# 3x3 convolutions with one source: the fourth input difference moves from VectorE to GpSimd

### What is the reference?

```python
def _conv(x, w, b, pad, groups=1):
    y = lax.conv_general_dilated(x, w, (1, 1), [(pad, pad), (pad, pad)], dimension_numbers=('NCHW', 'OIHW', 'NCHW'), feature_group_count=groups)
    return y + b[None, :, None, None]
...
hx = _conv(x, p['conv0_w'], p['conv0_b'], 1)
...
residual = _conv(d, p['d0_w'], p['d0_b'], 1)
return x + residual
```

### What was edited?

In convolutions with one source, GpSimd also makes difference 3, as the fourth of a unit, and VectorE makes none; the waits on VectorE's difference fall away there. Convolutions with two sources keep their split.

```diff
@@ -182,7 +182,8 @@
     SLABS, VS = 3, 2
-    by_pool = [(j, s) for j in (1, 2) for s in range(ns)] + [(0, s) for s in range(ns)]
+    alone = ns == 1
+    by_pool = [(j, s) for j in ((1, 2, 0, 3) if alone else (1, 2)) for s in range(ns)] + [(0, s) for s in range(0 if alone else ns)]
     per = len(by_pool)
@@ -227,7 +228,8 @@
                 reach(sp, v_made, (k - SLABS + 1) * per)
-                reach(sp, last_v, (k - SLABS + 1) * ns)
+                if not alone:
+                    reach(sp, last_v, (k - SLABS + 1) * ns)
@@ -270,7 +272,7 @@
                     d0, d1, d2, d3 = entries(k, s)
-                    a, b, op = ((d0, d2, ALU.subtract), (d1, d2, ALU.add), (d2, d1, ALU.subtract))[j]
+                    a, b, op = ((d0, d2, ALU.subtract), (d1, d2, ALU.add), (d2, d1, ALU.subtract), (d3, d1, ALU.subtract))[j]
                     pool.tensor_tensor(diff[k % VS][s][j][:], a, b, op).then_inc(v_made, 1)
@@ -292,7 +294,8 @@
                 pe.wait_ge(v_made, (k + 1) * per)
-                pe.wait_ge(last_v, (k + 1) * ns)
+                if not alone:
+                    pe.wait_ge(last_v, (k + 1) * ns)
@@ -354,7 +357,8 @@
-            last_difference(0)
+            if not alone:
+                last_difference(0)
             dve.wait_ge(w_loaded, 16)
@@ -368,7 +372,7 @@
             for k in range(NU + 1):
-                if there(k + 1):
+                if there(k + 1) and not alone:
                     last_difference(k + 1)
```

### What does the profiler show before the change?

One profiled execution on the slowest core, in us unless ns is written; L12 is line 12 of the kernel. 1 busy time (PEld: TensorE's weight loads), 2 busy tenths in 40 slices (PEclk: granted clock), 3 DMA queues, 4 the chain that ended last, 5 costly groups with the idle time before them and its releaser, 6 DMA issues. The chain is left out here.

```text
span 7336.9 us, 87989 instructions
## 1 busy us (share of the span) xinstructions
PE 5212.0 (71%) x29814; PEld 1849.8 (25%) x30006; DVE 5287.3 (72%) x5867; ACT 4292.9 (59%) x4546; POOL 3933.6 (54%) x1456
## 2 busy tenths in 40 slices
PE   8896776677777677698777774324498757778897
PEld 2672111111111111132311131111132212254462
DVE  7114999999999899765399946434556467687696
ACT  2225999899999899776299932111111312345657
POOL 6563999899999899500299804013475235400000
PEclk9998999999999999999899987557799978899898
DMA  6557111101131101277400052213556869944445
GB/s 192 180 179 230 24 24 34 70 35 24 24 46 24 46 35 46 61 198 181 130 1 12 1 142 40 53 52 115 217 171 172 252 202 255 258 118 144 164 126 195
DMA packets 892914, 820.38 MB, mean 112 GB/s; under 512 B 448274, under 2 KB 778792, under 8 KB 866168
## 3 DMA queue, kind: packets, MB, share of 16 engines
q1 hardware_dynamic: 850168, 802.34, 38.5%
q10 hardware_dynamic: 42368, 13.17, 0.8%
HBM read 510.70 MB, written 304.65 MB: 111 GB/s over the span
## 5 line engine op out<-in xcount | busy, mean ns | idle before, releaser
L1275 POOL TENSOR_TENSOR ag_D<-ag_X 128x2048 f32<-128x2048 f32 (+15 forms) x920 | 2818.5, 3098 | 837.7 <-DMA ag_X<-h 725.2
L1339 PE MATMUL ag_slot<-ag_S,ag_w 128*128 128x512 bf16 x4770 | 1457.1, 385 | 870.8 <-DVE ag_J L1379 783.2
L1379 DVE TENSOR_TENSOR ag_J<-ag_J,ag_slot 128x1024 f32<-128x1024 f32 x1220 | 1431.1, 1214 | 84.6 <-DMA ag_J<-xj 47.1
L1389 DVE SCALAR_TENSOR_TENSOR ag_J<-ag_slot,ag_J 128x1024 f32<-128x1024 f32 (+11 forms) x1660 | 1459.5, 931 | 0.0
L1306 ACT ACTIVATE ag_slot<-ag_D 128x1024 f32<-128x1024 f32 x1240 | 1271.0, 1025 | 163.3 <-DVE ag_J L1389 92.8
L1290 ACT ACTIVATE ag_A<-ag_D 128x2048 f32<-128x2048 f32 x620 | 1174.1, 1894 | 0.0
L1339 PEld LDWEIGHTS ag_slot<-ag_S,ag_w 128*128 128x128 bf16 x4960 | 282.0, 97 | 2263.5 <-DVE ag_J L1379 1366.1
L1332 PE MATMUL ag_dist<-ag_A,ag_given 128*32 128x512 f32 x4960 | 662.4, 606 | 23.6
L274 POOL TENSOR_TENSOR dc_v<-dc_slab 128x1152 f32<-128x1152 f32 (+3 forms) x144 | 316.6, 2233 | 399.1 <-DMA dc_slab<-skip 303.1
L1298 ACT ACTIVATE ag_S<-ag_dist,ag_limit 128x512 bf16<-128x512 f32 x620 | 471.4, 760 | 1.0 <-PE ag_dist L1332 1.0
L274 POOL TENSOR_TENSOR c_v<-c_slab 128x1152 f32<-128x1152 f32 x96 | 256.0, 2694 | 379.4 <-DMA c_slab<-r 215.8
(11 more groups left out here) (226 smaller groups left out, 8230.0 us busy)
## 6 DMA issues: line engine op xcount, KB each, us to landing
ag_X<-h SPq DMA_DIRECT2D x18, 2048.0 KB, 12.2
xj<-ag_J SPq DMA_DIRECT2D x18, 2048.0 KB, 7.4
c_mul<-gated SPq DMA_DIRECT2D x128, 256.0 KB, 9.1
wa_x<-r SPq DMA_DIRECT2D x128, 256.0 KB, 2.9
u<-wa_x SPq DMA_DIRECT2D x128, 256.0 KB, 2.4
mn_x<-u SPq DMA_DIRECT2D x64, 512.0 KB, 5.3
cpe_band<-in_band SPq DMA_DIRECT2D x16, 1792.0 KB, 8.4
gr_hj<-h SPq DMA_DIRECT2D x168, 128.0 KB, 2.9
```

The source lines that it names most:

```text
L1275: pool.tensor_tensor(self.tile_part(self.d[u % self.DEPTH][:], u, piece), self.span(g, axis, there, there + hi - lo), self.span(g, axis, l ...
L1339: mm = self.nc.tensor.matmul(self.slot[v % self.SLOTS][:, b, :], self.w[:, weights + 2 * h + b, :], self.s[u % 3][:], start=False, stop=Tr ...
L1379: dve.tensor_tensor(best, best, new, ALU.max).then_inc(self.dve_steps, 1)
L1389: dve.scalar_tensor_tensor(out=best, in0=self.slot_part(v, lo, hi), scalar=-1.0, in1=best, op0=ALU.mult, op1=ALU.max)\
```

### What were the times without the change?

| what | value |
|---|---|
| median of 3 runs | 7333.6 us (7332.98 to 7336.73) |
| profiled execution, its own time | 7338.77 us |
| span of the profiled execution | 7336.9 us |
| busy PE / DVE / ACT / POOL | 5212.0 / 5287.3 / 4292.9 / 3933.6 us |
| mean granted TensorE clock | 0.914 of full speed |
| DMA mean | 112 GB/s |
| L274, GpSimd's differences in conv0, d0, c1 and c2, 192 in all | from 23.8 to 183.0, 5583.6 to 5757.2, 5953.9 to 6393.7 us |

### What did the forecast say?

It took VectorE to bound d0's loop and something else the other loops, with openings waiting for VectorE's weight sums: 7333.6 us less 13 (openings) and 8 (d0's loop) gives 7313 us, range 7297 to 7331.

### Faster or slower?

About level: a run takes 0.33% less time than it did.

The changed kernel takes 7312.4 us (median of 7 runs, 7291.4 to 7322.8) against 7333.6 us before. The ratio is 0.9967, 95% interval 0.9955 to 0.998, so it is faster by 15 to 33 us. The profiled execution took 7322.8 us, with a span of 7321.0 us.

The account below looks back on a forecast made before the run.

Parts of the forecast that it names:

- The shorter opening saves 3.2 us in each of four stages: Opening of the four single-source convolutions: first product waits only for two GpSimd differences, 4.7 us; 13 us saved in all.
- 0.5 us a unit in d0's loop, 8 us: d0's loop: VectorE's 3.22 us difference delays the addition by about 1 us; removing it saves 8 us over 16 units.
- Next to nothing to win in c1: c1's loop: 10.7 us a unit with TensorE busy 58.27 of 60 us, so almost no gain.
- Nothing from c2's loop: c2's loop: no gain expected, as for conv0's loop.
- The way to a slower kernel: d0 and c1 loops: GpSimd's differences and VectorE's operations wait for each other, +22 us, 7343 us; chance of slower 0.07.
- GpSimd's fourth difference fits into its idle time: Loops of the single-source convolutions: the fourth difference, some 2.3 us, should fit where GpSimd is idle.

### Why was the prediction right in the total and wrong in how it is made up?

The forecast was 7313 us, 13 us from the openings of four stages and 8 us from d0's loop; measured were 7312.4 us and, in a second session, 7310.0 us. That the total fits so closely is in part luck: the openings gave more than forecast, d0's loop less, and c2's share is not known.

**Main cause.** VectorE, rid of the fourth difference, makes the weight sums before the first slab lands, so that the first product comes 4.3 us after GpSimd's start instead of 7.9 us, and the loops of d0 and c1 no longer carry the difference on VectorE. conv0, d0 and c1 together took 591.9 us before (one execution), 573.2 and 573.6 us in two executions of the changed kernel, and 576.1 us in the kernel that is changed everywhere but in c2. These 16 to 19 us are most of the measured 21 to 24. In the first of the three, the earlier first product makes 3 x 3.6 = 10.8 us of that, and the shorter stretches from the first product to the last join 5.7 us in d0, 1.5 us in c1 and 0.6 us in conv0.

**"The shorter opening saves 3.2 us in each of four stages": right at the first product, wrong as a saving that stays.** In the changed kernel the first product comes 3.6 us earlier after GpSimd's start in every stage. But with the weights first and the difference left on VectorE, conv0, d0 and c1 together saved only 7.3 us of the 10.8 us by which their first products came earlier (5.3 us of 9.7 when tried again with c2 left as before), and the whole kernel came out at 0.9999 and 0.9993 of the time before, both intervals holding 1. It is c1 that gave it back: conv0 was 4.5 and 3.6 us shorter and d0 6.0 and 4.1 us, but c1 3.2 and 2.4 us longer, its loop up from 176.9 to 184.0 and 183.0 us. The step that failed is the adding up: a shorter opening was counted as a shorter stage, with the loop behind it taken as unchanged.

**"0.5 us a unit in d0's loop, 8 us": too large, and gained in another place.** The forecast was that VectorE's 3.2 us difference outlasts ScalarE's step and delays the addition, and that the addition itself stays as long as it is. d0's stretch from the first product to the last join fell by 5.7 and 4.8 us in the two executions of the changed kernel and by 3.2 us with c2 left as before, 0.2 to 0.4 us a unit. The delay by the difference went, but waits for the transfer of the operand took its place (3.50 us in one unit looked at, with the DMA share at 1.09 before and after): from the second joins to the additions' starts 15 units took 56.7 us before, and 55.8 and 56.6 us in the changed kernel. What became shorter is the addition (median 4.2 us before, 3.7 us after; over 15 units 59.3 us, then 51.1 and 52.1 us). About 3 us of that were lost again between the mixes and the second joins (61.1 us over 16 units, then 64.3 and 63.8 us).

**"Next to nothing to win in c1": right as a difference of the two kernels, wrong about the difference's worth.** Its stretch is only 1.5 us shorter, but against the early start with the difference still on VectorE it is 8 to 9 us shorter (175.4 and 175.1 against 184.0 and 183.0 us). With the old late start and the difference moved, it fell to 171.6 us in one execution. So in c1 taking the difference off VectorE was worth 5 us with the old start and 8 to 9 us with the early one, where 6 to 7 us of it make up for what the early start costs. TensorE's 58.27 busy us of 60 had been read as a floor; with the move and the late start TensorE was busy 118.80 of 120 us, a unit in 10.4 us instead of 10.7.

The two halves by themselves, conv0, d0 and c1 together: weights first and the difference left on VectorE -7.3 us (-5.3 us when tried again); the difference moved, but the first unit's made by VectorE ahead of the weights as before (the loop alone) -12.1 us; both -18.7, -18.3 and -15.8 us. Here they about add up, with the loops the larger part, where the forecast had the openings. That the changed kernel's own stages show 10.8 us at the first product and less in the loops is no contradiction: the early start alone lengthens c1's loop by 6 to 7 us, and the move takes that away.

**"Nothing from c2's loop": not refuted, and not settled.** Two executions of the changed kernel had c2 at 284.0 and 277.9 us. With VectorE's difference left in c2 it took 279.1, 283.4, 280.8 and 281.2 us, and with GpSimd's fourth difference in two variants 288.6 us (the first unit's left to VectorE) and 275.3 us (the weight sums held back). All lie in the same band; the DMA share there is over 1 (1.08), its units wait for transfers, and their lengths go up and down from one to the next. Why the whole kernel gained only 0.04% with the loop alone (0.9996 of the time before, 0.9987 to 1.0006), where three stages gained 12.1 us, is open: c2's 288.6 us accounts for 9.5 us of it in that one execution, but whether that comes with the variant or by chance was not tried, and the rest of the program, which no edit touched, differs by up to 12 us between profiled executions.

**The way to a slower kernel**, addition and GpSimd's differences waiting for each other in every unit, did not come about: the addition got shorter, and the multiplication in c1 kept its length (3631 ns before, 3692 ns after). GpSimd's fourth difference fits into its idle time, as forecast, if barely: four take 8.5 us of conv0's unit of 10.3 us (2.12 us each), and 10.4 us in d0, beside the addition, where most units take 10.3 to 10.9 us.

**Why the weight sums were slow.** In the kernel before they ran beside GpSimd's differences; in d0 these begin at 5583.59 and go on for 14.02 us. From the timeline:

```profile
5584.82 0.35 DVE L359 TENSOR_SCALAR d_w_mid<-d_w 128x192 f32<-128x192 f32 x1
5585.09 2.01 DVE L360 TENSOR_TENSOR d_w_outer<-d_w 128x192 f32<-128x192 f32 x1
5587.14 4.34 DVE L364 SCALAR_TENSOR_TENSOR d_w_sum<-d_w_outer,d_w_mid 128x192 f32<-128x192 f32 x2
```

Held back until the slab was there, with no difference ahead of them, the three sums still took 2.1 to 2.2 us each, and the kernel 7318.3 us. Run ahead of GpSimd they took 0.35 us each. The Trainium skill, "SBUF — State Buffer", section "Who interferes with whom", says that a VectorE instruction with two SBUF inputs contends with a GpSimd instruction that reads SBUF, and that one with at most one SBUF input, outside the 2-port perf modes, does not. The trace agrees: the weight step with one input takes 0.35 us beside GpSimd and without it. Whether it runs in such a mode no run here shows.

### What carries over to other kernels?

Let VectorE do set-up work with two SBUF inputs before the slab that GpSimd waits for has landed: here each such step cost 0.35 us there and 2.0 to 2.2 us beside GpSimd, about as long as one of GpSimd's differences (2.12 us). Don't count an earlier start as a shorter stage until the loop behind it has been looked at: in conv0 and d0 the gain stayed, in c1 the loop lost more than the start had won. And when two parts of an edit are sized, test them singly even if the total is right: here d0's loop was sized too large and c1's answer to the early start was missing, and the sum hid both.

### What did the runs show that was not expected?

c1's loop changed its pace with when it was entered: its units, the same work in the same order, took 10.3 to 12.0 us before, three of 15 over 11 us, and with the earlier start alone 10.4 to 12.0 us, about half of them 11.7 to 12.0; the loop took 184.0 and 183.0 us in two kernels instead of 176.9 in the one execution before. And c2, whose units wait for transfers, differs by 6 us between two executions of the same kernel, more than a quarter of the whole effect studied; the rest of the program, which no edit touched, took between 6454 and 6466 us in the profiled executions. Stage lengths out of the traces told the parts apart where the total times could not.
